# A batch's last products and column sums swapped in TensorE's order, with ScalarE's row sums spread

## What was changed

The change has three parts. In TensorE's order, half-group g27 moves ahead of m19 (it holds the last products that read the stored unit (0,0) of the batch before), s0 comes after g29 instead of g30, and s1 ahead of g31. ScalarE takes at most 3 row sums after a group's copies, none after the group that has the square, and the square comes after both copies of that group. VectorE's variance moves behind pair 8 from behind pair 7.

```diff
-MEAN_AT, VARIANCE_AT = 4, 7
+MEAN_AT, VARIANCE_AT = 4, 8
 RESIDUAL_AT, CENTRE_AT, NORMALISE_AT = 5, 9, 16
-SQUARE_AT, ROOT_AT = 8, 11
+SQUARE_AT, ROOT_AT = 9, 11
+
+ROWS_AT_ONCE = 3
...
     "second": """
...
-        g26 m19 t15 g27 g28 g29 a0 g30 s0 a1 g31 s1""",
+        g26 g27 m19 t15 g28 a0 g29 s0 a1 g30 s1 g31""",
     "middle": """
...
-        g26 m19 t15 g27 g28 g29 a0 g30 s0 a1 g31 s1""",
+        g26 g27 m19 t15 g28 a0 g29 s0 a1 g30 s1 g31""",
     "last": """
...
-        g26 m19 t15 g27 g28 g29 g30 g31""",
+        g26 g27 m19 t15 g28 g29 g30 g31""",
...
                     if has(b, 1) and (kind == "t" or (kind, item) == ("s", 0)):
                         multiplied = [ring_before("pair", m) for what, m in order[:i] if what == "m"]
-                        ready = max((n + 1 for what, n, earlier in multiplied if what == "pair" and not earlier), default=0)
-                        for c in range(2 * rows, NC if kind == "s" else 2 * ready):
+                        ready = 2 * max((n + 1 for what, n, earlier in multiplied if what == "pair" and not earlier), default=0)
+                        with_squares = kind == "t" and any(n == SQUARE_AT for n, _ in GROUPS[item][1])
+                        until = NC if kind == "s" else rows if with_squares else min(ready, rows + ROWS_AT_ONCE)
+                        for c in range(rows, until):
                             sum_row(b, parity, c)
-                        rows = max(rows, ready)
+                        rows = max(rows, until)
                     if (kind, item) == ("s", 0):
                         copy_column_sums(b, parity)
                 if b == B - 1:
-                    for c in range(2 * rows, NC):
+                    for c in range(rows, NC):
                         sum_row(b, parity, c)
```

## The program it belongs to

```
Ws  = 0.5 * (W + W^T)              # W is adj[b], 2048 x 2048
K   = Ws * sigmoid(U @ U^T)        # U: 2048 x 16, the same for all batches
d   = rsqrt(max(K.sum(-1), 1e-12))
y   = w_scale * (d * K * d) @ x    # x: 2048 x 64
out = layernorm(x + y)             # over the 64 channels
```

## The kernel as it stood

| | |
|---|---|
| time, median of 3 | 511.69 us (507.35 to 513.61) |
| profiled execution: its time / its span | 507.88 us / 506.1 us |
| TensorE (PE) matmul busy | 450.1 us, 89% |
| VectorE (DVE) busy | 409.3 us, 81% |
| ScalarE (ACT) busy | 344.4 us, 68% |
| GpSimd (POOL) busy | 338.0 us, 67% |
| DMA moved, rate over the span | 143.71 MB, 284 GB/s |
| granted TensorE clock, mean | 0.993 |

### One profiled run, no edit

One profiled execution on the slowest core, in us unless ns is written; L12 is line 12 of the kernel. 1 busy time (PEld: TensorE's weight loads), 2 busy tenths in 40 slices (PEclk: granted clock), 3 DMA queues, 4 the chain that ended last, 5 costly groups with the idle time before them and its releaser, 6 DMA issues.

```text
span 506.1 us, 14916 instructions
## 1 busy us (share of the span) xinstructions
PE 450.1 (89%) x5680; PEld 240.4 (48%) x5680; DVE 409.3 (81%) x772; ACT 344.4 (68%) x965; POOL 338.0 (67%) x323
## 2 busy tenths in 40 slices
PE   4788589999999998999899998989899898999992
PEld 2444334455445454555455544545454544555540
DVE  4699769689998899788989799879999798975433
ACT  3488848777678668677768767865877767885321
POOL 0378826785778857985878757884789667882100
PEclk9999999999999999999999999999999999999997
DMA  8889979999699987999799979998899979950020
GB/s 260 288 319 387 318 271 265 384 351 333 201 346 339 385 256 223 387 364 337 226 376 365 361 236 319 344 387 266 232 377 376 317 247 293 365 166 3 1 63 21
DMA packets 104983, 143.71 MB, mean 284 GB/s; under 512 B 39376, under 2 KB 39376, under 8 KB 104912
## 3 DMA queue, kind: packets, MB, share of 16 engines
q1 hardware_dynamic: 101120, 141.84, 82.1%
q10 hardware_dynamic: 3792, 0.92, 0.8%
HBM read 138.54 MB, written 4.19 MB: 282 GB/s over the span
## 4 chain that ended last, share of the span: by engine, by line
PE 30%; DMA 15%; ACT 3%; DVE 2%; issue 2%; SPq 1%; ACTq 0%; DVEq 0%
PE y L1141 14%; DMA w_ring<-in_adj_dram 11%; PE y L1155 6%; PE mirror L1060 5%; DMA out_dram<-res 4%; PE turned L1114 4%; SPq L566 1%; PE mirror L1133 1%; ACT back L903 1%; ACT summed_row L877 1%; ACT y_t L909 1%; DVE x_scaled L720 0%; PE turned L1133 0%; DVE s_store L692 0%; DVE mirror L676 0%
## 5 line engine op out<-in xcount | busy, mean ns | idle before, releaser
L645 POOL TENSOR_TENSOR colacc<-colacc,s_store 128x512 f32<-128x512 f32 (+2 forms) x232 | 265.4, 1144 | 57.0 <-DVE s_store L692 28.3
L676 DVE TENSOR_TENSOR mirror<-mirror,w_ring 128x512 f32<-128x512 f32 (+1 forms) x320 | 180.9, 611 | 43.7 <-DMA w_ring<-in_adj_dram 21.8
L1141 PE MATMUL y<-s_store,x_scaled 128*64 128x512 f32 (+3 forms) x640 | 200.1, 545 | 4.1 <-DVE x_scaled L720 4.0
L692 DVE TENSOR_TENSOR s_store<-mirror,a_store 128x512 f32<-128x512 f32 (+1 forms) x320 | 179.2, 602 | 14.4 <-PE y L1141 13.0
L903 ACT ACTIVATE back<-turned 128x512 f32<-128x512 f32 x210 | 116.8, 595 | 89.1 <-PE turned L1114 51.5
L877 ACT ACTIVATE summed_row<-s_store 128x512 uint8<-128x512 f32 (+1 forms) x320 | 177.0, 565 | 0.0
L1155 PE MATMUL y<-back,x_scaled 128*64 128x512 f32 (+3 forms) x504 | 161.6, 532 | 0.0
L1060 PEld LDWEIGHTS mirror<-ident,w_ring 64*128 64x128 f32 x2176 | 89.5, 149 | 122.5 <-issue 66.4
L1060 PE MATMUL mirror<-ident,w_ring 64*128 64x64 f32 x2176 | 113.5, 242 | 18.7 <-DMA w_ring<-in_adj_dram 11.2
L1114 PE MATMUL turned<-ident,s_store 64*128 64x64 f32 x1680 | 73.3, 226 | 12.4 <-ACT back L903 12.4
L1141 PEld LDWEIGHTS y<-s_store,x_scaled 128*64 128x64 f32 x640 | 53.8, 137 | 61.2 <-issue 47.6
(11 more groups left out here) (73 smaller groups left out, 212.3 us busy)
## 6 DMA issues: line engine op xcount, KB each, us to landing
w_ring<-in_adj_dram SPq DMA_DIRECT2D x256, 512.0 KB, 7.3
x_in<-in_x_dram SPq DMA_DIRECT2D x8, 512.0 KB, 7.2
out_dram<-res SPq DMA_DIRECT2D x6, 512.0 KB, 7.3
out_dram<-res ACTq DMA_DIRECT2D x1, 512.0 KB, 3.9
out_dram<-w_ring ACTq DMA_DIRECT2D x3, 128.0 KB, 2.6
res<-in_L_gnn_U_dram SPq DMA_DIRECT2D x1, 128.0 KB, 4.0
out_dram<-w_ring SPq DMA_DIRECT2D x1, 128.0 KB, 2.3
w_col<-in_L_gnn_w_scale_dram ACTq DMA_DIRECT2D x1, 0.5 KB, 3.4
```

Of the source, the lines that this page charges most:

```text
L645: pool.tensor_tensor(acc, acc, chunk, ALU.add).then_inc(cols_added, 1)
L676: dve.tensor_tensor(chunk, chunk, row_halves(w_blocks(m, k, col0 // P, KB)), ALU.add).then_inc(summed, 1)
L692: dve.tensor_tensor(row_halves(s_store[:, at:at + width]), mirrored_chunk(parity, c), row_halves(a_store[:, a0:a0 + width]), ALU.mult).the ...
L1141: pe.matmul(y[lane(J), J % 2, P * block0:SB], x_scaled[:, KB * I + k, :], s_store[:, at:at + SB - P * block0], start=first[J] == ("natural ...
```

## On the chip

Change in run time: +1.8%.

The changed kernel took 518.57 us (median of 6 runs, 517.72 to 521.17), the kernel before beside it 510.22 us. The ratio, taken from fast runs, is 1.0181, with a 95% interval of 1.0138 to 1.0224: slower, by 8 to 9 us. The profiled execution took 518.87 us, with a span of 517.0 us against 506.1 us. The mean granted clock was 0.971 to 0.981 in all six runs, against 0.993 in the trace of before.

The account below looks back on a forecast made before the run. TensorE was taken to bound the stretch where the change acts, so only its waits, about 5 us in 57 us, could be won. The terms -7 -5 +5 +1 = -6 us gave 505.5 us, range 499 to 512.

Parts of the forecast that it names:

- Both copies ahead of ScalarE's square: Mid-batch: removes nearly all of TensorE's 1.27 us wait for ScalarE's copy at a turning, 6 x 1.2 = 7 us won.
- A held half of products behind the turned column sums: Batch boundary: about 1 us of products hides most of 1.06 us waiting for copy and scaled x, 6 x 0.9 = 5 us.
- A new wait of 0.8 us per batch: At the column sums, asked for about 1.3 us sooner than GpSimd's slack of 1.03 us allows: 6 x 0.8 = 5 us back.
- Waits for loads: TensorE's waiting for loads, 1.8 us in the 57 us stretch, takes perhaps 1 us more.
- The way named for the other side: GpSimd keeps its pace, TensorE's 2.5 us become waiting at the column sums, the boundary hides half: 5 us lost, 516 us.

## Review

### Why the prediction was wrong

The forecast was 505.5 us, in a range of 499 to 512; measured were 518.57 us, 1.8% above the kernel before.

The main cause: the variance was computed one pair later, but ScalarE's root of it kept its place, behind the 12th tile. ScalarE, which now came to the root sooner, stood still there for 3.3 us per batch (0.4 us before), and three row sums of 1.5 us in sum stood between the root and the copies that TensorE was waiting for. TensorE waited 2.27 us per batch, and in four of six batches its clock fell to half behind that wait. With the root alone moved two tiles later, the kernel took 508.51 us; with only those row sums moved away from behind the root, 506.67 us; with only TensorE's order put back, still 518.57 us. It takes both parts: with only the variance moved, the kernel before took 510.64 us (1.8 us at the root), and with only ScalarE's row sums and square changed, 507.5 us (1.9 us at the root).

Point by point:

- Both copies ahead of ScalarE's square were to remove nearly all of a wait of 1.27 us in each of 6 batches, 7 us. This wait did vanish, in every batch. The step that failed is taking that for a gain of the mid-batch: ScalarE's next command in order was the root, and nobody had asked when its input would be there. By arriving earlier, and with the variance later, ScalarE turned 1.27 us of waiting at one turning into 2.27 us at one two groups on. Over the whole trace the waits for ScalarE's copies rose from 12.4 to 18.1 us: the term of -7 us was +5.7 us. The later variance was seen only as something that delays GpSimd's normalisation; its other reader, the root on ScalarE, was left out.
- A held half of products behind the turned column sums was to hide most of 1.06 us of waits per batch, 5 us. It hid about 0.1 us. The wait of 0.68 us lies between two turnings, the second of which needs copies of the first. The half was put ahead of both, so it delayed the first by as much as it filled; 0.67 us remained.
- A new wait of 0.8 us per batch was allowed for at the column sums, 5 us. In the changed kernel there was none (1.7 us in the whole trace against 2.4 us), since TensorE was late. With the order alone changed there was: 6.2 us, and the kernel took 515.77 us. The slack of 1.03 us that this term started from was read in one batch; in three other batches of the kernel before, the column sums already waited 0.7 to 1.0 us. And the term left out that GpSimd's end moves with what stands behind the column sums of the batch before.
- Waits for loads were to grow by 1 us. They grew by 4.9 us. One trace of each kernel does not tell how much of that is the change: the eight traces had between 11.2 and 19.8 us of such waits, and the kernel with the root moved, no slower than before, had 17.2 us.
- The way named for the other side, GpSimd holding its pace while TensorE waits for it at the column sums, gave 516 us. That it was near the measured time is luck, since the column sums hardly waited. It describes the order alone (515.77 us) far better. It also shows in the kernel with the root moved: there the column sums waited 5.1 us, and what was won in mid-batch did not show in the time, 508.51 us against 510.14 us before, no certain difference.
- The clock was not in the forecast. In four of six batches the granted clock fell to 0.50, the lower of its two levels, behind the wait, and TensorE's busy time is 5.3 us longer, about 1.3 us for each fall: of the 10.9 us by which the span grew, as large a part as the 5.7 us of longer waits for copies. With TensorE's order put back, two batches of one trace both had the wait of 2.27 us; the one with a fall took 57.26 us, the one without 55.78 us, no longer than the batches of the kernel before (55.5 to 56.4 us). The falls are not all of it: the last such batch, without a fall, took 58.6 us in that trace and 59.0 us in the changed kernel's, against 56.9 us before. The page "TensorE: Matmul & The Clock Gate" of the Trainium skill, in "What's actually happening", says that the clock is gated by how busy TensorE has lately been; the trace agrees, as each of the four falls came within 2 us of the end of that wait. In the changed kernel itself the price does not stand out (57.27 us with a fall, 57.62 us without, where loads were waited for 1.6 us longer). No run kept the wait and took away the falls, so how the loss divides between the two is known only from these rows.

That commands behind the root had to wait is seen in the changed kernel's trace: the tiles turned at 373.27 us stood uncopied until 376.96, behind the root that waited until 375.3 and the row sums after it. The same page of the Trainium skill, in "Architectural detail", has ScalarE as a strict first-in, first-out engine; the trace agrees.

The order alone costs 5.6 us, and most of that is explained by the rows of its trace. It leaves two halves of products, not one, between a batch's column sums and the next batch's own transposes. GpSimd's additions behind them then came 1.1 us later after the column sums (it waited 4.99 us in place of 3.85), the last one too, and for that one the next column sums wait: a batch took 57.1 us on average, in place of 55.9. Not settled is how much of the 7.4 us of longer waiting for loads in that trace belongs to the order. Also open is the order together with ScalarE's edits and the variance in its old place, which no run tried.

### What to carry to other kernels

When a producer is moved later, look up every engine that reads its result and move each reader with it, or check that what stands behind the reader can wait: on an engine that works in order, a short blocked command holds up everything, and the filler behind it (here row sums) adds its own length. When a consumer engine is made faster, ask what its next command waits for. A filler hides a wait only if it stands between the command that starts the awaited work and the one that needs it. In a loop, a step that is moved ahead leaves more work behind it: look whether the engine that it waits for is fed by that work.

### What the runs showed of the hardware that was not expected

TensorE's clock can fall to its lower level behind a wait of about 2 us in the middle of dense work. Waits of 2.27 us were followed by a fall to 0.50 in four batches out of six of the changed kernel, and in three out of six with the order put back; a wait of 1.52 us for a load (root moved), one of 1.95 us at the column sums (order alone) and two of 0.67 and 0.94 us for loads within 2 us (order put back) were followed by one once each. None of the six waits of 1.27 us in the trace of before was. The length of the wait does not settle it: the same wait of 2.27 us was followed by a fall in one batch and not in the next, and waits of 2.81 us (before, ended at 59.66 us), 2.99 us (order alone, at 91.53 us) and 3.24 us (root moved, at 63.36 us) were followed by none. Two windows of the kernel with the root moved, whose wait ended at 204.76 us:

```profile
207.00:209.00 2.00, 2.00 (x12) 0.39 (x10) 1.66 (x3) 0.00 (x0) 1.86 (x2) 0.51 1.07 393
209.00:211.00 2.00, 2.00 (x38) 1.35 (x36) 0.95 (x2) 1.46 (x3) 1.86 (x2) 1.00 0.73 274
```

In the stretch from 207 to 209 us the granted clock is half; by 209 us, 4.2 us after the end of the wait, it is full again.
